# A spectral, expert and convolution kernel: conv weights prepared by GpSimd, weight magnitudes in two batches

## What was changed

The 3x3 kernel is prepared by GpSimd in two steps, signs and then the rest, ahead of its first partition reduction. The absolute sum over taps stays with VectorE and is moved into the mode stage; the sum over partitions is a matmul with a 128 x 128 matrix of ones. The weights' magnitudes come in two batches, both ahead of the loop: w1 and gate, then w2, conv and f1. The root of the first layer norm of the loop ("P0") is made by ScalarE, with a reciprocal by VectorE, and the low halves of w1 and w2 change places in VectorE's order.

```diff
-        ones = sb("ones", [B, P])
+        ones = sb("ones", [P, P])
...
+        cvt = cvs[:, :, :, :].rearrange("p k a c -> p (k a c)").bitcast(F32)
...
-        BY_ROOT = ("X3", "L2", "L3", "Z1", "Z2", "Z3")
+        BY_ROOT = ("P0", "X3", "L2", "L3", "Z1", "Z2", "Z3")
...
-        batches = [(0, S_W2), (S_W2, S_CV), (S_CV, NS)]
+        batches = [(0, S_W2), (S_W2, NS)]
...
-        def prepare_conv(dve, step):
...
+        def conv_signs(pool, step):
+
+            g = nc.gpsimd
+            pool.wait_ge(conv_in, 32)
+            step(g.tensor_scalar(cva, cvr, 0.0, None, ALU.is_gt))
+            step(g.tensor_scalar(cvt, cvr, 0.0, None, ALU.is_lt))
+            step(g.tensor_tensor(cva, cvt, cva, ALU.subtract))
+
+        def conv_kernel(pool, step):
+
+            g = nc.gpsimd
+            pool.wait_ge(cv_sum, 1)
+            step(g.tensor_scalar(cvr, cvr, -1.0, 1.0, ALU.max, ALU.min))
             k3 = cva.rearrange("p (k c) -> p k c", c=C)
+            step(g.tensor_tensor(k3, k3, cvsc[:, :].unsqueeze(1).to_broadcast([P, TAPS, C]), ALU.mult))
+            step(g.tensor_tensor(cva, cva, cvr, ALU.subtract))
+            step(g.tensor_tensor(cva, cva, cvr, ALU.add))
+            g.tensor_tensor(cva, cva, cvm, ALU.mult).then_inc(cv_ok, 1)
...
                 if hi == 1:
                     pe.wait_ge(spec_a, 4)
                     pe.wait_ge(spec_d, 4)
+                    pe.wait_ge(ones_ok, 1)
+                    pe.wait_ge(cv_abs, 1)
+                    mm(PA[:, 3 * CH:3 * CH + C], ones[:, :], cvsum[:, :], start=True, stop=True).then_inc(cv_ps, 1)
...
                 for m in range(NM):
+                    if hi == 1 and m == 24:
+                        pe.wait_ge(cv_sum, 1)
...
@@ scalar, at its start, and at the first layer norm of the loop @@
+            act.wait_ge(pool_step, 3)
+            acti(th[:, 0:1], eps[:, 1:2], ACT.Sqrt).then_inc(act_step, 1)
...
             ln_sq_("P0")
+            ln_root_("P0")
             split_hi_("P0", xh[:, :, :])
@@ gpsimd @@
-            step(nc.gpsimd.memset(ones[:, :], 1.0))
+            nc.gpsimd.memset(ones[:, :], 1.0).then_inc(ones_ok, 1)
+            conv_signs(pool, step)
+            conv_kernel(pool, step)
...
             all_magnitudes(0)
-            pool.wait_ge(cv_abs, 1)
-            nc.gpsimd.partition_all_reduce(cvsc[:, :], cvsum[:, :], P, bass.bass_isa.ReduceOp.add).then_inc(cv_sum, 1)
             all_magnitudes(1)
...
-            ln_rs_("P0")
...
-                if cp == 0 and e == 6:
-                    all_magnitudes(2)
@@ vector @@
             for k in range(8):
                 combine(k)
+                if k == 1:
+                    dve.wait_ge(conv_in, 32)
+                    v.tensor_reduce(cvsum[:, :], cvr.rearrange("p (k c) -> p c k", c=C), X, ALU.add,
+                                    apply_absolute_value=True).then_inc(cv_abs, 1)
+                if k == 3:
+                    dve.wait_ge(cv_ps, 1)
+                    v.tensor_scalar(cvsc[:, :], PA[:, 3 * CH:3 * CH + C], -1.0 / (2 * TAPS * C), None,
+                                    ALU.mult).then_inc(cv_sum, 1)
...
             magnitudes(dve, 0)
             scales(dve, step, 0)
-            prepare_conv(dve, step)
+            dve.wait_ge(w2_in, 16)
+            dve.wait_ge(f1_in, 16)
+            dve.wait_ge(cv_ok, 1)
+            magnitudes(dve, 1)
+            scales(dve, step, 1)
             low_half(dve, S_GW)
+            low_half(dve, S_W1)
...
-            dve.wait_ge(w2_in, 16)
-            magnitudes(dve, 1)
-            scales(dve, step, 1)
             add_spherical(0)
             dve.wait_ge(conv0_ok, 1)
             ln_a("P0", tiles(0))
             add_spherical(1)
             ln_b("P0")
             add_spherical(2)
+            ln_c("P0", xh[:, :, :])
+            add_spherical(3)
+            split_low("P0", xh[:, :, :])
             low_half(dve, S_W2)
-            ln_c("P0", xh[:, :, :])
-            split_low("P0", xh[:, :, :])
-            add_spherical(3)
-            low_half(dve, S_W1)
...
-                if cp == 0 and e == 5:
-                    dve.wait_ge(f1_in, 16)
-                    magnitudes(dve, 2)
-                if cp == 0 and e == 7:
-                    scales(dve, step, 2)
```

More of the change, by code:

```diff
@@ L217, in build @@
         w_hi, w_lo = sem("w_hi"), sem("w_lo")
-        cv_abs, cv_sum, cv_ok = sem("cv_abs"), sem("cv_sum"), sem("cv_ok")
+        cv_abs, cv_ps, cv_sum, cv_ok = sem("cv_abs"), sem("cv_ps"), sem("cv_sum"), sem("cv_ok")
         m0_ready, m0_free = sem("m0_ready"), sem("m0_free")
@@ L226, in build @@
         rt_ps, rt_ok, rt_exp = sem("rt_ps"), sem("rt_ok"), sem("rt_exp")
+        ones_ok = sem("ones_ok")
         sel_ok0, sel_ok1 = sem("sel_ok0"), sem("sel_ok1")
@@ L262, in dft_out @@
                                   PC[:, (2 + k % 2) * CH:(3 + k % 2) * CH].rearrange("p (c x) -> p c x", c=8)).then_inc(xf_ok, 1)
-        def prepare_conv(dve, step):
[L266 to L276, removed]
-            k3 = cva.rearrange("p (k c) -> p k c", c=C)
[L278 to L282, removed]
+        def conv_signs(pool, step):
[8 more added lines that the diff above has]
+            step(g.tensor_scalar(cvr, cvr, -1.0, 1.0, ALU.max, ALU.min))
+            k3 = cva.rearrange("p (k c) -> p k c", c=C)
+            step(g.tensor_tensor(k3, k3, cvsc[:, :].unsqueeze(1).to_broadcast([P, TAPS, C]), ALU.mult))
+            step(g.tensor_tensor(cva, cva, cvr, ALU.subtract))
+            step(g.tensor_tensor(cva, cva, cvr, ALU.add))
+            g.tensor_tensor(cva, cva, cvm, ALU.mult).then_inc(cv_ok, 1)
         def magnitudes(dve, n):
@@ L730, in _ @@
             pe.wait_ge(rt_ok, 2)
-            mm(PC[0:B, 0:E1], ones[:, 0:B], rt[:, 2, :], start=True, stop=True).then_inc(rt_ps, 1)
+            mm(PC[0:B, 0:E1], ones[0:B, 0:B], rt[:, 2, :], start=True, stop=True).then_inc(rt_ps, 1)
             turn("L3")
@@ L734, in _ @@
             pe.wait_ge(rt_ok, 3)
-            mm(PC[:, CH:CH + 2 * B], ones[:, :], rt[:, 10, :], start=True, stop=True).then_inc(rt_ps, 1)
+            mm(PC[:, CH:CH + 2 * B], ones[0:B, :], rt[:, 10, :], start=True, stop=True).then_inc(rt_ps, 1)
             mm(PC[0:E1, 0:P], rt[:, 9, :], spread[:, :], start=True, stop=True).then_inc(rt_ps, 1)
@@ L937, in _ @@
             ln_sq_("P0")
+            ln_root_("P0")
             split_hi_("P0", xh[:, :, :])
             acti(th[:, 0:1], tab[:, 0:1], ACT.Silu).then_inc(act_step, 1)
-            act.wait_ge(act_step, 1)
+            act.wait_ge(act_step, 2)
             xt_out(0)
```

## The program it belongs to

```python
# x: 4 x 32 x 32 x 64
x = x + L0_conv(_ln_c(x), weights, pct, w)        # real FFT, Legendre, mode product, and back
t = _to_tokens(x)
t = t + L0_ffn(_ln_t(t), gate_w, gate_b, w1, w2, w3)  # 16 experts, top 2, silu(x w1) * (x w2), w3
x = _from_tokens(t, x)
x = x + L1_conv(_ln_c(x), w, pruning_mask)        # 3x3
t = _to_tokens(x)
t = t + L1_ffn(_ln_t(t), Wr, br, W1, b1, W2, b2, gamma, beta)  # 8 experts, routed per image

# the 3x3 kernel that L1_conv uses
scale = mean(abs(w), axis=(0, 1, 2), keepdims=True)   # one per output channel
kernel = (scale * sign(w) - clip(w, -1, 1) + clip(w, -1, 1)) * pruning_mask
```

## Baseline

| | us |
|---|---|
| time, median of 3 runs | 392.45 (391.64 to 393.19) |
| span of the profiled execution, first to last instruction | 389.5 |
| PE busy | 298.7 (77%) |
| DVE busy | 276.4 (71%) |
| ACT busy | 193.3 (50%) |
| POOL busy | 211.5 (54%) |
| L1076, 114 products of POOL | 149.8, 1.345 each |
| PE, 123 to 151 us | 16.72 busy, mean granted clock 0.76 |
| PE, 151 to 340 us | 175.83 busy, mean granted clock 1.00 |

### Its profile

How to read it: one execution, slowest core, us unless ns; L and a number is a source line. 1 busy time by engine, 2 the same in 40 slices (tenths; PEclk the granted TensorE clock), 3 DMA queues, 4 the chain that set the end, 5 groups by cost and what they waited for, 6 DMA issues and landing times.

```text
span 389.5 us, 8077 instructions
## 1 busy us (share of the span) xinstructions
PE 298.7 (77%) x3134; PEld 152.3 (39%) x3134; DVE 276.4 (71%) x525; ACT 193.3 (50%) x283; POOL 211.5 (54%) x189
## 2 busy tenths in 40 slices
PE   1753549745996488999989999899999996549950
PEld 1653538632432122333334333244332356536540
DVE  5864234868993398789975888945899557665496
ACT  2696333734552423555554455463555644354840
POOL 6940000230392177897978778696579951073063
PEclk9995596986999669999999999999999999955995
DMA  6985561000694015745139344066343000000002
GB/s 195 374 324 199 191 242 63 3 0 0 245 361 157 0 55 190 277 138 193 76 111 322 134 168 138 9 225 261 109 162 109 1 2 0 2 0 3 3 30 81
DMA packets 14845, 50.16 MB, mean 129 GB/s; under 512 B 2644, under 2 KB 3544, under 8 KB 13400
## 3 DMA queue, kind: packets, MB, share of 16 engines
q1 hardware_dynamic: 14808, 49.66, 35.3%
HBM read 48.34 MB, written 1.31 MB: 127 GB/s over the span
## 4 chain that ended last, share of the span: by engine, by line
PE 37%; DVE 16%; ACT 4%; issue 3%; DVEq 0%; ACTq 0%
PE PC L647 11%; PE PA L633 6%; PE PA L634 5%; PE PC L599 3%; PE PA L637 3%; PE PA L638 3%; DVE Wm L1335 2%; DVE stats L1149 1%; PE PC L637 1%; PE PC L638 1%; ACT Wm L951 1%; DVE stats L1156 1%; DVE stats L1150 1%; PE PC L557 1%; DVE Wm L1151 1%
## 5 line engine op out<-in xcount | busy, mean ns | idle before, releaser
L1076 POOL TENSOR_TENSOR regL<-Wm 128x512 f32<-128x512 f32 x114 | 149.8, 1345 | 52.7 <-issue 28.3
L951 ACT ACTIVATE Wm<-PA,inv 128x512 f32<-128x512 f32 x128 | 87.0, 687 | 86.7 <-PE PA L634 86.3
L1335 DVE SCALAR_TENSOR_TENSOR Wm<-PA,inv,Wm 128x512 f32<-128x512 f32 x86 | 62.9, 744 | 29.6 <-ACT Wm L951 21.8
L647 PE MATMUL PC<-regL,w 128*64 128x512 f32 x256 | 70.4, 631 | 2.8 <-ACT regL L906 2.8
L633 PE MATMUL PA<-regL,w1s 128*128 128x512 f16 x128 | 50.3, 393 | 0.7 <-ACT Wm L951 0.5
L634 PE MATMUL PA<-regL,w1s 128*128 128x512 f16 x128 | 49.7, 388 | 0.0
L637 PE MATMUL PA<-regL,w2s 128*128 128x512 f16 x86 | 33.6, 391 | 12.8 <-DVE Wm L1335 12.8
L1335 DVE SCALAR_TENSOR_TENSOR Wm<-PC,inv,Wm 128x512 f32<-128x512 f32 x42 | 31.3, 744 | 11.1 <-ACT Wm L951 10.2
L633 PEld LDWEIGHTS PA<-regL,w1s 128*128 128x128 f16 x128 | 12.7, 100 | 57.0 <-ACT Wm L951 44.0
L638 PE MATMUL PA<-regL,w2s 128*128 128x512 f16 x86 | 33.6, 391 | 0.0
L1050 POOL PARTITION_ALL_REDUCE amaxr<-amax x3 | 1.1, 376 | 56.5 <-DVE amax L288 49.1
(11 more groups left out here) (219 smaller groups left out, 549.8 us busy)
## 6 DMA issues: line engine op xcount, KB each, us to landing
Wm<-gate_rows SPq DMA_DIRECT2D x63, 512.0 KB, 4.3
Wm<-in_modes SPq DMA_DIRECT2D x8, 1024.0 KB, 8.5
Wm<-in_w SPq DMA_DIRECT2D x2, 1024.0 KB, 6.3
res<-in_x SPq DMA_DIRECT2D x4, 256.0 KB, 3.8
Wm<-in_pct_inv SPq DMA_DIRECT2D x1, 1024.0 KB, 7.8
out<-res SPq DMA_DIRECT2D x4, 256.0 KB, 2.5
Wm<-in_pct_fwd SPq DMA_DIRECT2D x1, 512.0 KB, 5.8
w<-in_w SPq DMA_DIRECT2D x1, 512.0 KB
```

The costliest lines, as they stand in the source:

```text
L647: last = mm(yp[C * half:C * half + C, :], w3[:, e, :], hid[(2 * it + half) % HSL], start=(e == 0), stop=(e == E0 - 1))
L951: acti(ssb[u % 4], h1p[u % 2], ACT.Silu, scale=inv[:, S_W1:S_W1 + 1]).then_inc(silu_ok, 1)
L1076: nc.gpsimd.tensor_tensor(hid[u % HSL], tsb[u % 4], gbc[it % RING][:, half * CH:(half + 1) * CH], ALU.mult).then_inc(hid_ok, 1)
L1335: v.scalar_tensor_tensor(out=tsb[u % 4], in0=h2p[u % 3], scalar=inv[:, S_W2:S_W2 + 1], in1=ssb[u % 4], op0=ALU.mult, op1=ALU.mult).then_in ...
```

## Timing with the edit

The edit saved 4.8% of the run time.

The changed kernel takes 373.72 us (median of 4 runs, 372.12 to 375.9) against 392.82 us for the kernel before, measured again beside it (391.64 to 395.02). The ratio is 0.9518, 95% interval 0.9468 to 0.9568: about 19 us less.

What follows compares the result with a forecast made beforehand. From 93 us the prediction saw a loop of TensorE, VectorE, ScalarE and GpSimd handing tiles around a short ring of buffers. 392.45 less 12 (loop) and 3 net (entry) gave 377.5 us, range 373 to 383.

Steps and rivals of the forecast that it cites:

- GpSimd's two stops: First quarter of the loop: 7.39 and 7.57 us with nothing to wait for, read as GpSimd changing kind of work and back.
- The loop's term: Expert loop: without the third batch's pair of stops, 12 us counted of 13.5 us lost, GpSimd's pace being nearly TensorE's.
- The pace of 3.05 us: TensorE in the loop: spacing of four-matmul groups before the stops, so three rounds would need 9.15 us, not 22.67.
- The entry's term: Ahead of the loop: loop entry about 3 us sooner, net of about 1 us returned by GpSimd's later first weight reduction.
- VectorE's lighter load: Ahead of the loop: about 5 us of conv work leaves VectorE, two reductions of 0.7 to 1.2 us come in.
- a wait of 2.15 us: Loop entry: wait for GpSimd that making the first root on ScalarE would remove, 2.15 us.
- GpSimd's late first reduction: Ahead of the loop: eight conv passes of some 1.4 us plus a 7.4 us switch, first reduction about 68 us, not 66.60.
- The rival: Ahead of the loop: conv passes and switch 20 us late, delaying all scales and loop entry, 397 us; slower given 0.04.

## Afterwards

### Why the prediction was right, and which terms it sized too small

**The main cause.** The prediction put most of the gain on GpSimd's two stops in the expert loop, 7.39 and 7.57 us, around a partition reduction of 0.38 us, and read them as the cost of changing GpSimd from elementwise work to a partition reduction and back. That is shown. Putting the third batch of magnitudes back into the loop gave back 14.6 us (the kernel took 386.55 us). A spare reduction at the same place, of ready data into a tile that nobody reads, cost 13.9 us (387.25 us), so neither the maxima, nor the scales, nor VectorE's wait for them was the cause. Merging the batches alone on the kernel before, so that the loop has no reduction, brought 12.3 us of the 18.9 by the ratios to the kernel before (379.31 us). The trace of the kernel before names the act: MODIFY_POOL_CONFIG on GpSimd's queue at 119.9 and at 127.4 us, 7.2 and 7.6 us ahead of the first instruction of the new kind. The Trainium skill, in "GPSIMD Engine Reference", section 2.1, says that this instruction can load new code into the engine and that the first call afterwards pays about 6 us which no instruction in the profile shows. The trace agrees in kind; its numbers, over all the kernels, are 5.8 to 7.6 us.

**The loop's term, 12 us, was too small: it is 14.3.** The prediction read 13.5 us off TensorE's projections, three rounds of the loop in 22.67 us in place of 9.15, and then took 1.5 off because GpSimd's own pace was nearly TensorE's. That deduction is the step that failed in size. Without the stops GpSimd made 14 products in a row in 18.62 us, 1.33 each, and TensorE's groups came 2.84 to 3.38 us apart from 107.74 us until a wait of 1.84 us at 131.3 us, which both kernels have. The pace of 3.05 us, taken from a round with additional small matmuls, was also a little slow: the three rounds now take 8.53 us. The 14.3 us, counted over five rounds of the loop, are 9.5 of TensorE standing still and 4.8 of its running at the slow clock afterwards.

**The entry's term, 3 us net, was also too small: it is 4.4.** The prediction counted VectorE's lighter load, a wait of 2.15 us for GpSimd's root, and about 1 us given back by GpSimd's late first reduction. The last was about right: eight conv passes took 1.39 to 2.16 us each (1.4 had been forecast), the change to reductions 6.5 us (7.4), and the first reduction came at 67.38 us, 0.78 later than before, 0.24 of it because the mode stage ended later. The lighter load did not bring the first residual add forward: it starts 14.9 us after the last combine, 14.8 before. VectorE's conv work there had been 6.3 us (67.82 to 74.11), not about 5; the third batch's reductions, the low half of w1 and a wait of 1.73 us for TensorE took its place. The gain is behind it. The row of 2.15 us did not show what GpSimd's root cost, because VectorE had filled the time with the low half of w2 (2.35 us), which the change moves behind the tile. In the kernel before, the sum of squares was ready at 82.74 and the normalised tile began at 87.74, 5.0 us; in the changed kernel it is 0.74 us. About 3 of the 5 were again a change of kind on GpSimd: its second reduction came at 76.63, the configuration at 78.9, and its first elementwise instruction at 85.73. When this change starts is set by VectorE, whose maxima the second reduction waits for. Without conv work on VectorE the second reduction comes at 72.77, and the change is over before it is needed. That holds even with the root left on GpSimd in the changed kernel (375.84 us): its instruction started at 82.03, 0.1 us after the sum of squares, and the tile came 2.11 us after that sum. So of the 4.3 us less between sum and tile, 2.9 come from the earlier change of kind and the moved low half, and 1.4 from ScalarE's root; the prediction had put 2.15 down to the root.

**How the parts add.** The root on ScalarE alone on the kernel before brought 1.3 us (390.47 us), since VectorE's low half of w2 then ended last. The conv passes put back on VectorE alone, in the changed kernel, cost 4.7 us by the ratios (377.23 us), 3.2 of it at the entry. Some 1.8 of these 3.2 are two small scale steps of VectorE that took 0.85 and 1.31 us for 0.17 each while GpSimd ran memsets, a meeting that the changed kernel does not have. In the changed kernel the root back on GpSimd cost 0.8 us at the entry; by time it was 375.84 against 373.72 us, of which a part is TensorE's clock in the profiled execution, and its share is not settled. The swap of the two low halves was not tried by itself.

**The rival.** That GpSimd's late conv passes would hold up all scales did not come about: the scales of the first batch were 0.77 us later than before, not 20.

**The total.** Forecast 377.5 us, range 373 to 383; measured 373.72. The main mechanism held; the entry gained more by the earlier change of kind and the moved low half than by the wait of 2.15 us that had been counted. Both terms were low, by 2.3 and 1.4 us. From the projection behind the loop wait of 1.84 us to the last convolution nothing changed (180.0 us for 180.1). The last stage took 56.7 us for 57.6: smaller matmuls ahead of its first large ones ran at full speed and not at the slow clock (0.38 us for 0.59), and 8 in place of 10 of the large ones were slow. No run ties this 0.9 us to a part of the change.

### What to carry to other kernels

Ask of a GpSimd row with a long idle time and no releaser whether the instruction before it was of another kind; here each change of kind took 5.8 to 7.6 us, whatever the instruction's own 0.4 us. Put all partition reductions next to each other and in a stage where GpSimd has nothing else to do, or make sums over partitions by a matmul with ones. When an engine fills a wait with other work, the idle time in its row understates what the awaited step costs: read the distance from the step's input to its user.

### What the runs showed of the hardware

- GpSimd's change between partition reduction and elementwise work took 5.8 to 7.6 us over all the kernels (5.8 with the third batch back in the loop, where the first reduction came at 66.10 us, 0.94 us after its input, and 7.6 in front of the spare reduction). It began when the queue came to it and not when the new data arrived: in the changed kernel the configuration stood at 75.8 us, behind the memsets, for products that ran at 99.8, and hid in a wait for the gate rows. Two reductions next to each other had no such gap, nor had memsets behind a reduction: in the kernel before they start at 76.88 us, as the reduction of 76.63 ends.
- The channel sum over partitions, once a GpSimd reduction of 0.87 us, took 0.44 us as a matmul with ones:

```profile
50.75 0.44 PE L506 MATMUL PA<-cvsum,ones 128*128 128x64 f32 x2
```

- VectorE's first two scale steps over 128x3 elements took 0.85 and 1.31 us with the conv work on VectorE, and 0.86 and 1.30 with the batches merged on the kernel before, each ending with a group of GpSimd's memsets; with no memset at the time they took 0.17 each in the changed kernel. Over 128x1, in the kernel before, they took 0.15 each beside the memsets. What decides this was not tried.
- After a wait of the same length, 1.84 to 1.86 us, TensorE's clock differed between the kernels' profiled executions: it stayed at full speed in the kernel before, the changed kernel, the one with the third batch in the loop and the one with the batches merged alone (0.38 us per matmul, projections 2.84 us apart), and fell to the slow level in those with the root on GpSimd and with the conv work on VectorE (0.63 us, about 4.5 us apart). The Trainium skill, in "TensorE: Matmul & The Clock Gate", section "What's actually happening", lists two states of the clock, 1.2 and 2.4 GHz; the rows agree, with matmuls starting 0.43 and 0.22 us apart. So 1.6 us of a difference between two traces can lie in the clock, where the work is the same.
